# Second layer's attention: next quad's scores placed before a quad's last transposes, banks swapped around the projections, product whole

**Profiler page.** One profiled execution on the slowest core, in us unless ns is written; L12 is line 12 of the kernel. 1 busy time (PEld: TensorE's weight loads), 2 busy tenths in 40 slices (PEclk: granted clock), 3 DMA queues, 4 the chain that ended last, 5 costly groups with the idle time before them and its releaser, 6 DMA issues.

```text
span 514.2 us, 9669 instructions; the slowest of 8 cores (509.5 to 514.2 us)
## 1 busy us (share of the span) xinstructions
PE 487.9 (95%) x3298; PEld 419.1 (82%) x3298; DVE 416.8 (81%) x891; ACT 297.7 (58%) x813; POOL 338.7 (66%) x502
## 2 busy tenths in 40 slices
PE   8999899999999999999999999999999999989892
PEld 7877788888888988888888888878997977667671
DVE  2868989989989888987987987968969788875775
ACT  3467657657756766657666766650312477777500
POOL 0659989999798993991970990798945866145110
PEclk9999999999999999999999999999999999999998
DMA  7346132321313221221220121123041322001001
GB/s 143 119 117 217 45 108 77 103 83 64 100 63 103 83 70 53 83 78 47 83 77 6 54 70 42 41 83 122 24 122 64 103 83 85 0 3 43 1 1 41
DMA packets 13009, 37.36 MB, mean 73 GB/s; under 512 B 1824, under 2 KB 2080, under 8 KB 12832
## 3 DMA queue, kind: packets, MB, share of 16 engines
q1 hardware_dynamic: 12960, 36.73, 23.2%
HBM read 36.20 MB, written 0.52 MB: 71 GB/s over the span
## 4 chain that ended last, share of the span: by engine, by line
PE 74%; DVE 10%; ACT 5%; DMA 4%; POOL 3%; issue 2%; SPq 1%; DVEq 0%; POOLq 0%; ACTq 0%
PE bank L573 21%; PE bank L575 21%; PE bank L574 21%; PE bank L944 3%; PE bank L739 2%; DMA stage<-in_w_kv 2%; ACT probs L1330 2%; DMA stage<-in_w_q 2%; PE bank L932 1%; PE bank L963 1%; POOL wq_l L440 1%; DVE pT_hl L1479 1%; ACT ring L1330 1%; DVE newton L1693 1%; PE bank L1024 1%
## 5 line engine op out<-in xcount | busy, mean ns | idle before, releaser
L438 POOL CAST wq_h<-stage 128x256 fp32r<-128x256 f32 x92 | 49.7, 540 | 62.3 <-PE bank L575 49.3
L440 POOL TENSOR_TENSOR wo_l<-stage,wo_h 128x256 fp32r<-128x256 f32 x96 | 84.4, 880 | 7.7
L440 POOL TENSOR_TENSOR wq_l<-stage,wq_h 128x256 fp32r<-128x256 f32 x92 | 77.1, 838 | 7.4
L1148 ACT ACTIVATE work<-bank 64x512 f32<-64x512 f32 (+3 forms) x113 | 63.9, 570 | 24.0 <-PE bank L575 15.4
L573 PE MATMUL bank<-xT_h,wq_h 128*128 128x512 f32 (+1 forms) x200 | 72.2, 361 | 3.9 <-POOL wq_l L440 2.0
L575 PE MATMUL bank<-xT_h,wq_l 128*128 128x512 f32 (+1 forms) x200 | 70.5, 352 | 0.0
L574 PE MATMUL bank<-xT_l,wq_h 128*128 128x512 f32 (+1 forms) x200 | 70.3, 352 | 0.0
L573 PE MATMUL bank<-wo_h,aT_hl 128*128 128x512 f32 x152 | 60.8, 400 | 2.3 <-DVE aT_hl L1479 1.4
L574 PE MATMUL bank<-wo_l,aT_hl 128*128 128x512 f32 x152 | 59.4, 391 | 0.0
L575 PE MATMUL bank<-wo_h,aT_hl 128*128 128x512 f32 x152 | 59.4, 391 | 0.0
L438 POOL CAST wo_h<-stage 128x256 fp32r<-128x256 f32 x96 | 57.1, 595 | 2.8 <-PE bank L575 2.8
(11 more groups left out here) (167 smaller groups left out, 1430.6 us busy)
## 6 DMA issues: line engine op xcount, KB each, us to landing
stage<-in_w_o SPq DMA_DIRECT2D x16, 512.0 KB, 3.6
stage<-in_w_q SPq DMA_DIRECT2D x14, 512.0 KB, 3.8
stage<-in_w_kv SPq DMA_DIRECT2D x16, 256.0 KB, 2.6
stage<-in_w_down SPq DMA_DIRECT2D x4, 512.0 KB, 3.5
probs<-in_xT SPq DMA_DIRECT2D x4, 256.0 KB, 5.7
stage<-in_w_q SPq DMA_DIRECT2D x4, 256.0 KB, 8.6
xn<-in_x SPq DMA_DIRECT2D x1, 1024.0 KB, 7.8
stage<-in_w_up0a SPq DMA_DIRECT2D x2, 512.0 KB, 4.0
```

The source lines that it names most:

```text
L438: nc.gpsimd.tensor_copy(w_h[key][:, piece], raw).then_inc(s_high, 1)
L440: last = nc.gpsimd.tensor_tensor(w_l[key][:, piece], raw, word(w_h[key][:, piece]), ALU.subtract)
L1148: return nc.scalar.activation(dst, src, ACT.Copy)
```

**Timings so far.**

| what | us |
|---|---|
| time, median of 3 runs (lowest to highest) | 515.38 (515.29 to 515.74) |
| the profiled execution's own time | 516.0 |
| its span on the slowest core, core 5 (cores 509.5 to 514.2) | 514.2 |
| TensorE busy over the span | 487.9 (95%) |
| VectorE, ScalarE, GpSimd busy over the span | 416.8, 297.7, 338.7 |
| stretch 435 to 441 us (quads 3 and 4): TensorE, VectorE, ScalarE busy of 6 us | 5.74, 5.93, 4.22 |
| stretch 465 to 471 us (quad 8): the same | 6.00, 3.97, 4.21 |

**Computes.**

```python
x = _layernorm(x + _L0_attn_ref(x, wq, wk, wv, wo))          # 32 query heads, 8 kv heads, window 128, rope
x = _layernorm(x + _L0_ffn_ref(x, w12, b12, w3, b3))         # silu(x1) * x2, 512 wide
x = _layernorm(x + _L1_attn_ref(x, w_attn, b_attn, w_proj, b_proj))
x = _layernorm(x + _L1_ffn_ref(x, w12, b12, w3, b3))

def _L1_attn_ref(hidden_states, w_attn, b_attn, w_proj, b_proj):
    q, k, v = jnp.split(hidden_states @ w_attn + b_attn, 3, axis=-1)
    ...                                                       # reshape to 32 heads of 16
    scores = jnp.einsum('bqhd,bkhd->bhqk', q, k) * SCALE
    rel = pos[None, :] - pos[:, None]
    scores = jnp.where((rel <= 0)[None, None], scores + slopes[:, None, None] * rel, -jnp.inf)
    attn = jax.nn.softmax(scores, axis=-1)
    out = jnp.einsum('bhqk,bkhd->bqhd', attn, v).reshape(B, S, HIDDEN)
    return out @ w_proj + b_proj
```

**Change tried.** Order of TensorE: a quad's scores are issued two quads ahead, just before the last unit's transposes of the current quad (after them in quad 6), where before they were issued one quad ahead at the start of a quad. `l1_pv` of the quad before is no longer cut in two around a projection. `units_of` gives the order of units in a quad, and alternates which T bank comes first after each quad that carries other work; the second half of the keys moves from quad 2 to quad 1 (first two chunks), and into `T[1]`. On VectorE two masks come before a quad's normalise and reciprocal, and the copies of the last units stand last; on ScalarE the order follows.

```diff
-        K_BANK, Q_BANK1 = ((bank[2], bank[3]), (T[0], T[0])), (O[0], O[1], T[0], T[1])
+        K_BANK, Q_BANK1 = ((bank[2], bank[3]), (T[1], T[1])), (O[0], O[1], T[0], T[1])
-        UP_BANK = (T[0], T[0]), (bank[2], bank[3])
+        UP_BANK = (T[1], T[0]), (bank[2], bank[3])
+        FILLED = (0, 1, 5, 6, 7, 8, 9)
+        def units_of(n):
+            first = sum(m < n for m in FILLED) % 2
+            pair = [4 * n + first, 4 * n + 1 - first]
+            return pair + ([pair[1] + 2, pair[0] + 2] if n in FILLED else [pair[0] + 2, pair[1] + 2])
...
# TensorE
+            l1_scores(1)
+            pe.wait_ge(s1_v, 3)
             for n in range(QUADS):
-                if n + 1 < QUADS:
-                    l1_scores(n + 1)
-                l1_transposes(4 * n)
-                l1_transposes(4 * n + 1)
-                if n in (0, 2, 5, 6, 7, 8, 9):
-                    if n > 0:
-                        l1_pv(n - 1, 0)
-                    pe.wait_ge(s1_pT[0], 2 * n + 1)
...
-                    if n > 0:
-                        l1_pv(n - 1, 1)
-                    l1_transposes(4 * n + 3)
...
-                    l1_transposes(4 * n + 2)
+                u0, u1, u2, u3 = units_of(n)
+                l1_transposes(u0)
+                l1_transposes(u1)
+                if n > 0:
+                    l1_pv(n - 1)
+                if n in FILLED:
+                    pe.wait_ge(s1_pT[u0 % 2], 2 * n + 1)
...
+                l1_transposes(u2)
+                if n < 4 or n % 2:
+                    l1_recip_transposes(out_of(n))
+                if n + 2 < QUADS and n != 6:
+                    l1_scores(n + 2)
+                if n == 0:
+                    pe.wait_ge(s1_v, 4)
+                elif n in (1, 6):
+                    pe.wait_ge(s1_k, 6 + n // 5 * 2)
...
+                l1_transposes(u3)
+                if n == 6:
+                    l1_scores(n + 2)
...
# ScalarE
-                if n in (9, 10):
-                    own_tanh(0, n - 9)
+                if n == 9:
+                    own_tanh(0, 0)
...
+                if n == 10:
+                    own_tanh(0, 1)
...
# VectorE
+                if n + 1 < QUADS:
+                    l1_mask(4 * n + 4)
+                    l1_mask(4 * n + 5)
+                if n < 4:
+                    l1_pT(u1)
                 if 1 < n < 6:
                     l1_normalise(n - 2)
...
                 if n < 4 or n in (5, 7, 9):
                     l1_recip(out_of(n))
                 if n + 1 < QUADS:
-                    l1_mask(4 * n + 4)
-                    l1_mask(4 * n + 5)
-                if n < 4:
-                    l1_pT(4 * n + 1)
-                if n + 1 < QUADS:
                     l1_mask(4 * n + 6)
                     l1_mask(4 * n + 7)
...
+                l1_pT(u2)
+                if n < 5 or n == 10:
+                    l1_pT(u3)
+                if n == 10:
+                    own_gate(0, 1)
```

More of the change, by code:

```diff
@@ L1081, in _ @@
             l1_values(2)
+            l1_scores(1)
+            pe.wait_ge(s1_v, 3)
             for n in range(QUADS):
-                if n + 1 < QUADS:
-                    l1_scores(n + 1)
-                if n == 0:
-                    pe.wait_ge(s1_v, 3)
-                l1_transposes(4 * n)
+                u0, u1, u2, u3 = units_of(n)
+                l1_transposes(u0)
                 if n == 0:
                     pe.wait_ge(s1_qraw, 4)
-                l1_transposes(4 * n + 1)
-                if n in (0, 2, 5, 6, 7, 8, 9):
-                    if n > 0:
-                        l1_pv(n - 1, 0)
-                    pe.wait_ge(s1_pT[0], 2 * n + 1)
+                l1_transposes(u1)
[3 more added lines that the diff above has]
+                    pe.wait_ge(s1_pT[u0 % 2], 2 * n + 1)
                     if n == 0:
                         l1_values(3)
-                    elif n in (2, 6):
-                        l1_keys(n // 4 * 2, 1)
-                        l1_keys(n // 4 * 2 + 1, 1)
+                    elif n in (1, 6):
+                        l1_keys(n // 5 * 2, 1)
+                        l1_keys(n // 5 * 2 + 1, 1)
                     elif n == 5:
@@ L1108, in _ @@
                         own_up(0, n - 8)
-                    if n > 0:
-                        l1_pv(n - 1, 1)
-                    l1_transposes(4 * n + 3)
[L1112 to L1123, removed]
-                    l1_transposes(4 * n + 2)
[L1125 to L1130, removed]
+                l1_transposes(u2)
[5 more added lines that the diff above has]
+                    pe.wait_ge(s1_v, 4)
+                elif n in (1, 6):
+                    pe.wait_ge(s1_k, 6 + n // 5 * 2)
+                elif n == 5:
+                    pe.wait_ge(s1_added, 1)
+                elif n == 7:
+                    pe.wait_ge(s2_xT, 2)
+                elif n in (8, 9):
+                    pe.wait_ge(s2_add, n - 7)
+                l1_transposes(u3)
+                if n == 6:
+                    l1_scores(n + 2)
             own_gated_transposes(0, 0)
@@ L1425, in _ @@
             for n in range(QUADS):
-                l1_pT(4 * n)
+                u0, u1, u2, u3 = units_of(n)
+                l1_pT(u0)
                 if n > 3:
-                    l1_pT(4 * n + 1)
-                if n in (9, 10):
-                    own_tanh(0, n - 9)
+                    l1_pT(u1)
+                if n == 9:
+                    own_tanh(0, 0)
                 if n + 1 < QUADS:
                     l1_exp(4 * n + 4)
+                    l1_exp(4 * n + 5)
+                if n == 7:
+                    own_xT_high(0)
+                if n + 1 < QUADS:
+                    l1_exp(4 * n + 6)
+                if n == 1:
+                    l1_k_high(0, 1)
+                    l1_k_high(1, 1)
                 if 0 < n < 5:
@@ L1437, in _ @@
                 if n + 1 < QUADS:
-                    l1_exp(4 * n + 5)
-                if n == 7:
-                    own_xT_high(0)
-                if n + 1 < QUADS:
[L1442 to L1446, removed]
                     l1_exp(4 * n + 7)
@@ L1450, in _ @@
                     l1_k_high(3, 1)
[L1451 to L1454, removed]
+                if 4 < n < 10 or n == 11:
+                    l1_pT(u3)
+                if n == 10:
+                    own_tanh(0, 1)
             l1_recipT(OUTS - 1)
@@ L1923, in _ @@
                     l1_values(3)
-                elif n == 2:
+                elif n == 1:
                     l1_k_low(0, 1)
@@ L1939, in _ @@
                     own_add(0, n - 8)
[L1940 to L1949, removed]
+                if n == 9:
+                    own_gate(0, 0)
+                l1_pT(u2)
+                if n < 5 or n == 10:
+                    l1_pT(u3)
+                if n == 10:
+                    own_gate(0, 1)
             own_gated_low(0, 0)
```

**Forecast.** TensorE was taken to set most of the second layer's attention, VectorE being tighter in quads 3 and 4; about 3.2 us removed and 4.4 us added gave net 1.2 us slower, 516.5 us, range 513.2 to 518.6.

**Effect.** New time over old: 1.0173, so slower.

The changed kernel took 524.85 us (median; 523.05 to 525.81) against 515.56 us: a ratio of 1.0173, 95% interval 1.015 to 1.0196. It is 9.3 us slower, where 1.1 us was forecast (516.5 against 515.38). A ratio is against executions of the kernel before taken alongside, and does not follow from the medians given here.

A forecast was written before the change was run, and what follows sets the result against it.

The forecast's parts named there:

- the terms that it added: Second layer's attention: about 3.4 us idle VectorE in quads 2 to 4 and about 1.0 us in quad 5; 4.4 us added.
- the net of 1.2 us: Whole change: 4.4 us added against about 3.2 us removed, so 1.2 us slower; slower by over 0.2% given chance 0.54.
- The loop through VectorE's copy: Quads 2 to 4: last unit's transposes behind mask-waiting scores idle VectorE about 1.1 us a quad, 3.4 us in all.
- The scores start 0.23 us after the last mask: Step of the loop estimate: last mask at 438.34, scores start 0.23 us later and end about 439.47.
- Removed: about 3.2 us: TensorE waits ahead of a quad's last transposes: key parts, feed-forward input and last exponentials shrink or go, about 3.2 us.
- 0.8 us of the keys' waits: TensorE's wait for the low key parts shrinks in one of its two places, about 0.8 of 1.6 us.
- 0.9 us for the feed-forward's input: TensorE's 0.9 us wait for the low part of the feed-forward's input is covered by scores in front.
- 1.5 us for the last exponentials: TensorE's 1.5 us wait for the last quad's exponentials goes, since its scores run a quad earlier.
- About 1.0 us in quad 5: Quad 5: normalise ahead of the output projection moves behind two masks of 0.51 us, about 1.0 us more waiting.

**Why the forecast was right in direction and wrong in size.**

The main cause of the 9.3 us is the order of TensorE in quads 1 to 4 of the second layer's attention: at full clock these took 24.7 us where they had taken 19.8. With the old order of the last unit, scores and reciprocals put back in quads 2 to 4 alone, 3.7 of these 4.9 us came back and the ratio fell from 1.0173 to 1.0091, which is about 4.2 us. Two steps of the forecast failed: waits that it took off came back elsewhere, and it let the scores start right behind the last mask. The sign is right because the terms that it added were there; the net of 1.2 us that it gave was the small difference of two sums, and the sum on the other side came to nothing.

- **The loop through VectorE's copy: right in kind.** The forecast said that the last unit's transposes, placed behind scores which wait for the masks, would hold VectorE's copy, and so lengthen a quad from 3.93 to about 5.0 us, 3.4 us in three quads. With only the reciprocals' transposes moved out of the way, quads 2, 3 and 4 took 5.42, 5.29 and 5.22 us; with the last unit put back ahead of the scores, 2.4 us came back of the 3.4.
- **"The scores start 0.23 us after the last mask": wrong.** They started 0.94 us after it in quad 3 and 0.79 us in quad 2. Directly ahead of the scores the new order has the transposes of the reciprocals. These need a row from GpSimd, which first splits the result of an earlier quad, which needs VectorE's normalise, which the change put behind two masks. TensorE waited 1.8 and 1.5 us there on the slowest core, the last part of it with the masks done, and the scores came only behind these transposes. The Trainium skill, "Trainium Architecture — The Big Picture", section "Inside one NeuronCore", says that each engine has its own instruction stream and that they meet only through semaphores; the trace agrees in that the scores, whose masks were done at 439.7 us, started at 440.64, behind the transposes of 440.28. The price was 1.2 to 1.3 us: as much came back when GpSimd alone made the rows ahead of its split, and when the transposes alone were moved behind the last unit.
- **"Removed: about 3.2 us": wrong, and in size the largest miss.** The forecast took off 0.8 us of the keys' waits, 0.9 us for the feed-forward's input and 1.5 us for the last exponentials, as if nothing else would wait in their place. The keys' waits did not shrink: the first fell from 0.8 to 0.4 us, the second rose from 0.9 to 1.6. The 0.9 us in quad 7 did go, and the quad fell from 5.59 to 5.16 us, but it was back at 5.6 once quad 6 had its old order. The 1.5 us for the last exponentials went too, but came back as four waits in the last two quads (0.41, 0.43, 0.76 and 0.25 us); together these went from 7.1 to 7.5 us. So quads 6 to 11, which the forecast had at least 2.4 us shorter, were 1.9 us longer.
- **Quad 6: missed.** Of these 1.9 us it grew by 1.35. The product with the values, now whole, stands ahead of the keys and no longer covers part of the wait for their low parts (0.9 us before, 1.6 after); and VectorE's copy of a unit, behind the layernorm, held TensorE for up to 0.9 us more. With the product cut again and the copy on ScalarE, quad 6 was back at 7.84 us.
- **"About 1.0 us in quad 5": right.** The forecast added it because the normalise moves behind two masks. The output projection waited 1.1 us for the split of quad 3; with the normalise back ahead of the masks quad 5 went from 8.36 to 7.21 us in the trace.
- **The clock: not in the sum.** On some cores the granted clock fell from 2.4 to 1.2 GHz for some microseconds behind the new waits, and the slowest core sets the time. From the first scores to the last product the cores took 82.6 to 84.8 us; before, at full clock, all took 74.4 or 74.5. So up to 2.2 us of the loss is a price on top of the waits. With the old orders back in quads 2 to 6 the clock held and the cores were within 0.11 us of each other again.

At full clock the sum is 4.9 us in quads 1 to 4, 1.2 in quad 5, 1.4 in quad 6 and 0.5 later: 8.0 us. Of the 4.9 us, 2.4 belong to the loop and 1.3 to the reciprocal rows; 1.2 stay open. The 1.3 us between 8.0 and the measured 9.3 are put down to the clock, as an estimate: no experiment changed the clock alone.

**What to carry to other kernels.**

Before moving work ahead on an engine, list everything that stands in front of what must run early and follow each of its inputs through the other engines' orders: here a reciprocal row whose input came by way of two other engines cost 1.3 us beside the 2.4 us of the loop that was seen. Judge an order by the length of the stretch and not by its line among the waits: with the reciprocals out of the way 3.3 us of waiting for them left the table and the waiting for masks rose from 1.2 to 4.1 us, yet the stretch was 1.3 us shorter. A wait that an order takes away counts as won only when what follows gets shorter: the 1.5 us for the last exponentials went, and the last two quads took 0.4 us more. And work that covered a wait, like the half product behind the keys, is missed in the place that it left.

**What the runs showed of the hardware.**

The clock of TensorE fell on one core and not on another in the same stretch of the same execution. On core 1 after the change TensorE was busy for 0.64 of 2 us, then the clock fell to half and came back:

```profile
431.00:433.00 2.00, 0.64 (x11) 0.31 (x3) 1.97 (x11) 1.56 (x9) 0.92 (x3) 1.00 0.00 0
433.00:435.00 2.00, 1.55 (x14) 0.97 (x14) 0.58 (x3) 1.72 (x8) 1.84 (x5) 0.73 0.02 4
435.00:437.00 2.00, 1.90 (x12) 1.50 (x9) 1.03 (x4) 0.40 (x1) 0.70 (x1) 0.50 0.07 27
437.00:439.00 2.00, 1.77 (x30) 1.05 (x28) 1.90 (x7) 1.34 (x5) 0.18 (x1) 0.92 0.74 244
```

Core 2 held full clock from 430 to 450 us, and its clock fell in quad 6 instead, behind a wait of 1.59 us that ended at 459.40:

```profile
459.00:461.00 2.00, 1.27 (x15) 0.79 (x15) 1.86 (x7) 0.49 (x1) 0.95 (x2) 0.94 0.00 0
461.00:463.00 2.00, 1.47 (x7) 1.50 (x8) 1.97 (x8) 0.35 (x1) 0.00 (x0) 0.50 0.03 8
463.00:465.00 2.00, 2.00 (x28) 1.21 (x27) 1.10 (x5) 1.74 (x5) 1.78 (x5) 0.50 0.02 4
```

It needed 16.8 us for quads 6 and 7 (10.1 and 6.7), core 5 at full clock there 14.4. The rows show idle time ahead of each fall, and 0.50 is 1.2 of 2.4 GHz. The Trainium skill, "TensorE: Matmul & The Clock Gate", section "HAM oscillation — how this bites in real kernels", tells of a kernel whose bursts of matmuls, parted by waits, each start at the lower clock. These rows agree in part: here too the lower clock comes behind a wait on another engine, of 1.81 us on core 1, but the matmuls right behind that wait still ran at full clock (1.00 from 433.4 to 433.9 us, 0.51 from 433.9 to 434.4).

Such a wait does not bring the fall each time. In the run where GpSimd alone made its rows earlier, all eight cores had the waits in quad 6 (1.6 us, and 0.8 or 0.9) and a granted clock of 1.00 from 420 to 470 us. So that the clock held when quad 6 was put back does not show that those waits had set it. Which core falls is not told apart by any run here.
